# Turning the next expert's rows inside the first product, and normalising attention's first batch in halves

**Profile.** The page is one execution under the profiler, slowest core; times in us unless marked ns, Lnnn a source line. Parts: engine busy times, 40 slices in busy tenths (PEclk is TensorE's granted clock), DMA queues, the critical chain, the costliest instruction groups (busy, mean ns, idle before and its releaser), DMA issues.

```text
span 2984.9 us, 75805 instructions
## 1 busy us (share of the span) xinstructions
PE 2836.4 (95%) x32180; PEld 1818.0 (61%) x32180; DVE 1670.7 (56%) x3922; ACT 1169.5 (39%) x2019; POOL 470.0 (16%) x331
## 2 busy tenths in 40 slices
PE   6999999999999499996999999999999999999978
PEld 5787878777777377774444454544545445454458
DVE  4676767676666222223566546665466654656532
ACT  3343434333433100003555535555355553555422
POOL 1333333334433301110000000000000000000012
PEclk9999999999999799998999999999999999999979
DMA  4333332323332322204000001000010000000214
GB/s 122 75 71 78 67 65 48 64 49 70 60 67 49 124 80 89 88 17 115 1 1 1 1 1 43 1 8 6 1 43 1 5 2 1 29 1 2 71 44 162
DMA packets 356991, 135.79 MB, mean 45 GB/s; under 512 B 286553, under 2 KB 344772, under 8 KB 356656
## 3 DMA queue, kind: packets, MB, share of 16 engines
q1 hardware_dynamic: 337776, 98.85, 14.8%
q10 hardware_dynamic: 13120, 20.97, 2.1%
q0 software_dynamic: 5760, 11.12, 1.1%
HBM read 79.58 MB, written 55.28 MB: 45 GB/s over the span
## 4 chain that ended last, share of the span: by engine, by line
PE 53%; DVE 1%; DMA 0%; ACT 0%; issue 0%; POOLq 0%; POOL 0%; DVEq 0%; ACTq 0%
PE at_ring L1894 17%; PE at_mix L1931 16%; PE at_ring L1850 9%; PE at_ring L1857 4%; PE at_ring L1863 4%; PE m_bank L1264 1%; PE m_bank L1276 1%; PE at_ring L1836 0%; PE at_ring L1829 0%; PE at_ring L1823 0%; DMA at_x_ln<-x 0%; PE m_bank L1250 0%; ACT m_hid L1189 0%; DVE at_row L1631 0%; DVE at_bn L1590 0%
## 5 line engine op out<-in xcount | busy, mean ns | idle before, releaser
L1514 ACT ACTIVATE at_E<-at_ring,at_ntop 128x1024 f32<-128x1024 f32 x512 | 571.0, 1115 | 722.4 <-DVE at_ntop L1613 722.3
L1613 DVE TENSOR_REDUCE at_ntop<-at_ring 128x1 f32<-128x1024 f32 x512 | 603.1, 1220 | 245.4 <-PE at_ring L1894 245.4
L1894 PE MATMUL at_ring<-m_rows,at_K 64*128 64x512 f32 x2048 | 510.3, 617 | 3.0 <-ACT at_E L1514 2.6
L1931 PE MATMUL at_mix<-at_E,at_Vs 128*64 128x512 f32 x2048 | 495.9, 605 | 0.0
L1894 PEld LDWEIGHTS at_ring<-m_rows,at_K 64*128 64x128 f32 x2048 | 176.7, 186 | 331.1 <-issue 167.4
L1850 PEld LDWEIGHTS at_ring<-m_w,m_w 128*128 128x128 f32 x1016 | 174.3, 191 | 203.7 <-issue 189.7
L1850 PE MATMUL at_ring<-m_w,m_w 128*128 128x256 f32 x1016 | 288.3, 407 | 0.6 <-ACT m_w L1496 0.6
L1931 PEld LDWEIGHTS at_mix<-at_E,at_Vs 128*64 128x64 f32 x2048 | 124.2, 136 | 181.2 <-issue 156.8
L1620 DVE RECIPROCAL at_rsum<-at_esum 128x2 f32<-128x2 f32 x256 | 42.2, 165 | 273.2 <-ACT at_E L1514 268.9
L486 ACT ACTIVATE dl_Y<-dl_low 128x1024 f32<-128x1024 f32 x32 | 32.8, 1025 | 348.9 <-PE dl_low L786 348.9
L1857 PEld LDWEIGHTS at_ring<-m_w,m_w 128*128 128x128 f32 x1016 | 148.8, 191 | 10.4
(11 more groups left out here) (222 smaller groups left out, 4052.8 us busy)
## 6 DMA issues: line engine op xcount, KB each, us to landing
dl_g_blocks<-dl_G SPq DMA_DIRECT2D x64, 256.0 KB, 4.0
m_w<-L_ffn_W ACTq DMA_DIRECT2D x10, 1024.0 KB, 6.4
m_w<-L_ffn_w ACTq DMA_DIRECT2D x10, 1024.0 KB, 6.4
dl_t_blocks<-dl_TB SPq DMA_DIRECT2D x32, 256.0 KB, 2.2
slots<-dl_empty SPq DMA_DIRECT2D x25, 260.0 KB, 2.9
m_w<-L_ffn_W SPq DMA_DIRECT2D x6, 1024.0 KB, 10.2
m_w<-L_ffn_w SPq DMA_DIRECT2D x6, 1024.0 KB, 9.4
m_rows<-slots SPq DMA_DIRECT2D x8, 650.0 KB, 4.2
```

Source lines behind the costliest of these rows:

```text
L1514: act.activation(E[:, i], ring[(2 * g + h) % 3][:].rearrange("p i s -> p (i s)"), ACT.Exp, bias=ntop[:, i:i + 1], accum_out=esum[:, i:i + ...
L1613: dve.tensor_reduce(ntop[:, i:i + 1], ring[(2 * g + h) % 3][:].rearrange("p i s -> p (i s)"), AX.X, ALU.max, negate=True).then_inc(ntop_ok, 1)
L1894: last = pe.matmul(ring[(2 * g + h) % 3][:, q], K[HEAD[h], n % 2, t * P:(t + 1) * P], Q[HEAD[h], n % 2, q * 512:(q + 1) * 512], start=True ...
L1931: last = pe.matmul(mix[HEAD[h], q], Vs[:, i], E[:, i, q * 512:(q + 1) * 512], start=(t == 0), stop=(t == TB - 1))
```

**Old kernel.**

- time, median of 3 runs (lowest, highest): 2991.15 us (2988.02, 2993.56)
- profiled execution: its own time, its span: 2986.71 us, 2984.9 us
- PE busy: 2836.4 us (95%)
- DVE busy: 1670.7 us (56%)
- ACT busy: 1169.5 us (39%)
- mean granted TensorE clock: 0.978
- first experts' products and turns: about 1046 to 1346 us of the span
- attention's entry, to its first scores: about 1353 to 1383 us of the span

**Computes.**

```python
# first experts, e = 0..7, ein[e] = the (at most) 640 normalised rows routed to e
h = jax.nn.relu(jnp.einsum('ecd,edf->ecf', ein, W1))      # d = 256, f = 1024
eout = jnp.einsum('ecf,efd->ecd', h, W2)
...
# second layer's attention, on _layernorm(x, axis=-1)
q = jnp.einsum('bsd,hpd->bhsp', x, q_w) + q_b
k = jnp.einsum('bsd,hpd->bhsp', x, k_w) + k_b
v = jnp.einsum('bsd,hpd->bhsp', x, v_w) + v_b
```

**Patch.** First experts: in blocks 5, 7, 9 and 11 of the first product the tiles 0 to 3 of the next expert are turned and copied, one after each block; tile 4 is turned after the product. `rowsT` has two halves, used by alternate experts. Attention: the first batch is loaded in four transfers of two tiles with a semaphore each; VectorE takes the statistics of five tiles, then normalises the first four, then does the other three and the second half. ScalarE takes the root in two halves, after one square root of `eps`. TensorE turns the first four tiles, waits for the weights, and turns the other four after the second projection. Later batches are as before.

```diff
@@ -941,6 +941,8 @@
     biased = b1 is not None
...
     NB = len(blocks)
+
+    turn_at = {} if biased else {2 * j + 5: j for j in range(nrow - 1)}
     on_act = NB if biased else NB // 2
...
     held = []
@@ -958,7 +960,7 @@
         w2 = [w[:].rearrange("p (f d) -> p f d", d=D) for w in hand.w2]
...
         rowsN = sb("rowsN", [rp, nrow, D])
-        rowsT = sb("rowsT", [P, KD, cap])
+        rowsT = sb("rowsT", [P, 2, KD, cap])
         hid = sb("hid", [P, FT, cap])
...
         if biased:
@@ -1028,17 +1030,17 @@
                 dve.tensor_scalar(rowsN[:, j], here[:, 0:D], here[:, D:D + 1], here[:, D + 1:D + 2],
...
-            def turned(e):
-                for j in range(nrow):
-                    dve.wait_ge(rT_ps, e * nrow + j + 1)
-                    if e:
-                        dve.wait_ge(h_ps, e * NB)
-                    dve.tensor_copy(rowsT[:, :, j * rp:(j + 1) * rp],
-                                    bank[j % 2][:, 0:KD * rp].rearrange("p (k t) -> p k t", k=KD)).then_inc(rT_ok, 1)
+            def turned(e, j):
+                dve.wait_ge(rT_ps, e * nrow + j + 1)
+                if e >= 2:
+                    dve.wait_ge(h_ps, (e - 1) * NB)
+                dve.tensor_copy(rowsT[:, e % 2, :, j * rp:(j + 1) * rp],
+                                bank[j % 2][:, 0:KD * rp].rearrange("p (k t) -> p k t", k=KD)).then_inc(rT_ok, 1)
...
                 normalise_row(0, j)
-            turned(0)
+            for j in range(nrow):
+                turned(0, j)
             for e in range(E_N):
...
                 if not biased:
@@ -1052,10 +1054,13 @@
                                           0.0, None, ALU.max).then_inc(h_dve, 1)
...
                             normalise_row(e + 1, todo.pop(0))
+                        if e + 1 < E_N and n in turn_at:
+                            turned(e + 1, turn_at[n])
                 for j in todo:
                     normalise_row(e + 1, j)
-                if e + 1 < E_N:
-                    turned(e + 1)
+                for j in range(nrow if e + 1 < E_N else 0):
+                    if j not in turn_at.values():
+                        turned(e + 1, j)
                 for j in range(nrow):
...
                     if e >= 2:
@@ -1066,17 +1071,17 @@
...
         def _(pe):
-            def turn_rows(e):
-                for j in range(nrow):
-                    pe.wait_ge(rN_ok, e * nrow + j + 1)
-                    if e * nrow + j >= 2:
-                        pe.wait_ge(rT_ok, e * nrow + j - 1)
-                    for k in range(KD):
-                        last = pe.transpose(bank[j % 2][:, k * rp:(k + 1) * rp],
-                                            rowsN[:, j, k * P:(k + 1) * P], ident[0:rp, 0:rp])
-                    last.then_inc(rT_ps, 1)
-
-            turn_rows(0)
+            def turn_row(e, j):
+                pe.wait_ge(rN_ok, e * nrow + j + 1)
+                if e * nrow + j >= 2:
+                    pe.wait_ge(rT_ok, e * nrow + j - 1)
+                for k in range(KD):
+                    last = pe.transpose(bank[j % 2][:, k * rp:(k + 1) * rp],
+                                        rowsN[:, j, k * P:(k + 1) * P], ident[0:rp, 0:rp])
+                last.then_inc(rT_ps, 1)
+
+            for j in range(nrow):
+                turn_row(0, j)
             for e in range(E_N):
...
                 pe.wait_ge(rT_ok, (e + 1) * nrow)
@@ -1090,11 +1095,14 @@
                         pe.wait_ge(h_dve if n % 2 else h_act, at // 2 - 1)
...
                         product = pe.matmul(bank[2 + n % 4][:, 0:half], w1[u][:, k, f * P:(f + 1) * P],
-                                            rowsT[:, k, q * half:(q + 1) * half],
+                                            rowsT[:, e % 2, k, q * half:(q + 1) * half],
                                             start=(k == 0), stop=(k == KD - 1))
                     product.then_inc(h_ps, 1)
-                if e + 1 < E_N:
-                    turn_rows(e + 1)
+                    if e + 1 < E_N and n in turn_at:
+                        turn_row(e + 1, turn_at[n])
+                for j in range(nrow if e + 1 < E_N else 0):
+                    if j not in turn_at.values():
+                        turn_row(e + 1, j)
                 for j in range(nrow):
...
                     if at >= 2:
@@ -1325,6 +1333,7 @@
         mv = sb("mv", [P, TB, 2])
...
         std = sb("std", [P, TB])
+        warm = sb("warm", [P, 1])
         rstd = sb("rstd", [P, TB])
...
         Q = hand.rows[:].rearrange("p (u s) -> p u s", u=2)
@@ -1357,6 +1366,7 @@
         s_ps, ntop_ok, e_ok, rsum_ok, vs_ok, c_ps, ct_ok = map(
...
         o_ps, y_ok = sem("o_ps"), sem("y_ok")
+        first_in = [sem(f"first_in{i}") for i in range(4)]
         gate_in, once_ok, numbered, sent = map(sem, ("gate_in", "once_ok", "numbered", "sent"))
...
             sem, ("m_stats", "m_moments", "m_std_ok", "m_rstd_ok", "xm_ok", "mt_ps", "mt_ok", "lg_ps", "lg_ok"))
@@ -1418,7 +1428,8 @@
...
         def _(sp):
-            sp.dma_start(x_ln[:], x_t[0]).then_inc(x_in, 16)
+            for i in range(4):
+                sp.dma_start(x_ln[:, 2 * i:2 * i + 2], x_t[0][:, 2 * i:2 * i + 2]).then_inc(first_in[i], 16)
             sp.dma_start(hand.cst[:], consts[:, 0:C_ALL]).then_inc(ident_in, 16)
...
             sp.dma_start(b_k[:], bk.rearrange("(a p) -> p a", p=P), allow_slow_non_contiguous=True).then_inc(bias_in, 16)
@@ -1487,9 +1498,10 @@
...
         def _(act):
-            def root(b):
-                act.wait_ge(moments, TB * (b + 1))
-                act.activation(std[:], mv[:, :, 1], ACT.Sqrt, bias=eps[:, 0:1]).then_inc(std_ok, 1)
+            def root(b, first=0, n=TB):
+                act.wait_ge(moments, TB * b + first + n)
+                act.activation(std[:, first:first + n], mv[:, first:first + n, 1], ACT.Sqrt,
+                               bias=eps[:, 0:1]).then_inc(std_ok, 1)
...
                 act.wait_ge(xT_ps, TB * b + j + 1)
@@ -1538,9 +1550,12 @@
                 act.activation(ex[:, 0:n], shifted[:, 0:n], ACT.Exp).then_inc(ex_ok, 1)
...
             act.wait_ge(eps_ok, 1)
-            root(0)
-            for j in range(TB):
-                keep_turned(0, j, bank[j][:, 0:KD * P])
+
+            act.activation(warm[:], eps[:], ACT.Sqrt)
+            for first in (0, TB // 2):
+                root(0, first, TB // 2)
+                for j in range(first, first + TB // 2):
+                    keep_turned(0, j, bank[j][:, 0:KD * P])
             act.wait_ge(bq_ok, 1)
...
                 keep_chunk(0, i, bank[i][:, 0:CH])
@@ -1585,16 +1600,18 @@
         @block.vector
...
             def statistics(b, j):
-                if j == 0:
-                    dve.wait_ge(x_in, 16 * (b + 1))
+                if b == 0 and j % 2 == 0:
+                    dve.wait_ge(first_in[j // 2], 16)
+                if b > 0 and j == 0:
+                    dve.wait_ge(x_in, 16 * b)
                 dve.bn_stats(bn[:, j], x_ln[:, j]).then_inc(stats, 1)
...
-            def inverse_root(b):
-                dve.wait_ge(std_ok, b + 1)
-                dve.reciprocal(rstd[:], std[:]).then_inc(rstd_ok, 1)
-                dve.wait_ge(rstd_ok, b + 1)
+            def inverse_root(done, first=0, n=TB):
+                dve.wait_ge(std_ok, done)
+                dve.reciprocal(rstd[:, first:first + n], std[:, first:first + n]).then_inc(rstd_ok, 1)
+                dve.wait_ge(rstd_ok, done)
...
                 since(dve, xT_ps, TB * b)
@@ -1724,10 +1741,16 @@
             dve.wait_ge(once_ok, 3)
...
                 dve.memset(reset[n][:, :, 0:1], 0.0).then_inc(once_ok, 1)
-            for j in range(TB):
+            half = TB // 2
+            for j in range(half + 1):
                 statistics(0, j)
-            inverse_root(0)
-            for j in range(TB):
+            inverse_root(1, 0, half)
+            for j in range(half):
+                normalise(0, j)
+            for j in range(half + 1, TB):
+                statistics(0, j)
+            inverse_root(2, half, half)
+            for j in range(half, TB):
                 normalise(0, j)
...
             for j in range(TB):
@@ -1779,7 +1802,7 @@
                     if a == STATS:
...
                     if a == NORM and t == 1:
-                        inverse_root(b + 1)
+                        inverse_root(b + 3)
                         normalise(b + 1, 0)
...
                         normalise(b + 1, t)
@@ -1933,11 +1956,15 @@
                 last.then_inc(c_ps, 1)
...
             pe.wait_ge(ident_in, 16)
-            for j in range(TB):
+            half = TB // 2
+            for j in range(half):
                 turn(0, j, bank[j][:, 0:KD * P])
...
             for i in range(TB):
-                pe.wait_ge(xT_ok, TB)
+                if i == 2:
+                    for j in range(half, TB):
+                        turn(0, j, bank[j][:, 0:KD * P])
+                pe.wait_ge(xT_ok, max(2 * (i % 4) + 2, i + 1) if i < 4 else TB)
```

**After the run.** New time over old: 0.9979, so close to no change.

The changed kernel took 2985.29 us (median of 17 runs, 2981.90 to 2990.98) against 2991.47 us for the kernel before (17 runs beside them): a ratio of 0.9979, 95% interval 0.9971 to 0.9986, so 6.2 us less, between 4 and 9. Measured again later, the same pair gave 0.9980 (0.9971 to 0.9988). The changed kernel's profiled execution took 2988.9 us with a span of 2987.1 us, longer than the span of 2984.9 us before. The reason lies ahead of the change: the first experts' first transpose starts at 1053.66 us here and at 1045.63 us before, and over the ten traces of this study that start varies from 1045.35 to 1053.66 us while the code ahead of it is the same. Spans are therefore compared stretch by stretch.

A forecast was written before the change was run, and what follows sets the result against it. TensorE was taken to bound both the expert boundaries and attention's entry. 4.3 us saved over seven boundaries, with 0.5 us lost at the entry, gave 3.8 us saved: 2987.3 us, range 2983.0 to 2992.0 us.

The forecast's parts named there:

- The likeliest of the three outcomes: Whole kernel: time within 0.2% of the kernel before, chance 0.67; faster by over 0.2% 0.26, slower 0.07.
- The waits between transposes vanish: Seven expert boundaries: TensorE's waits for VectorE's copies, 6.7 us over 16 waits, 0.96 us a boundary, should vanish.
- The block of transposes had hidden the last activation: Before an expert's second product: exposed last activation, 0.67 us late in the last expert, charged at 0.35 us a boundary.
- The transposes themselves stay as they are: Expert boundaries: only the waits go, the transposes stay; net 0.6 us a boundary, 4.3 us over seven.
- The first projection comes earlier, and is bound by the key weights: Attention's entry: first projection moves from 1369.42 us to about 1367.8 us, gaining 1.6 us; key weights land near 1366.5 us.
- the split load: Attention's entry: three further issues ahead of the key weights may add up to 1.2 us.
- The four tiles turned behind the second projection: Attention's entry: the second half of the transposes sits behind the projection and takes about 1.9 us.
- The full clock comes no earlier: Attention's entry: TensorE idles between first transposes and weights, so full clock, before at 1374 us, may come no earlier, or later.
- the sign of the entry: Attention's entry as a whole: 0.5 us lost, between 2.5 us gained and 2 us lost.

**Why the prediction was right on the experts and wrong on attention's entry.**

The forecast was 3.8 us saved, 2987.3 us, in a range of 2983.0 to 2992.0 us; the kernel took 2985.29 us, 6.2 us less than before. Direction and range held. The likeliest of the three outcomes, within 0.2%, was missed narrowly: 0.9979, whose interval (0.9971 to 0.9986) lies on both sides of that bound.

**The main cause.** In the traces 4.4 us are saved at the boundaries between the first experts, where TensorE waits less and its transposes overlap better, and 2.2 us at attention's entry, most of it TensorE's clock; the code behind the entry, which the change leaves alone, took 0.7 us more. That makes 5.8 us, beside 6.2 us in the times. The experts' stretch, from their first transpose to the issue of attention's load, went from 307.16 to 302.80 us with the whole change and from 307.16 to 302.52 us with the experts' half alone, and stayed at 307.22 us with attention's half alone.

**The waits between transposes vanish: right, but priced too high.** TensorE waited 6.7 us in 16 waits for VectorE's copies of the turned tiles, and the forecast divided them by the seven boundaries, 0.96 us each. Two of the 16, 0.8 us, belong to the first expert's own tiles, which the change leaves in a block, so a boundary had only 0.85 us. With four tiles spread through the first product TensorE waited just those 0.8 us.

**The block of transposes had hidden the last activation: right, but priced too low.** The forecast charged 0.35 us a boundary for it; it came to 0.46 us. With the fifth tile moved inside as well, the wait was 0.68 us and the time from one expert's second product to the next one's 0.22 us longer, just what that tile's transposes had covered.

**The transposes themselves stay as they are: this the forecast missed, and it made up for the other two.** The waits alone would have given 0.39 us a boundary (0.85 less 0.46), not the 0.6 us forecast. But in a block broken by waits the ten transposes held TensorE for 1.58 us a boundary, and spread out for 1.26 us, because between the matmuls of a product a pair costs only 0.22 us. Less 0.09 us by which the products' matmuls took longer, 0.62 us were saved a boundary. For the seven boundaries 4.3 us was forecast and 4.4 us came; that it agrees so closely is in part luck.

**The first projection comes earlier, and is bound by the key weights: right, with too low a price for the split load.** It moved from 16.63 us to 15.29 us after the load's issue, 1.3 us for 1.6 us forecast, and its wait was for the key weights' transfer. Splitting x cost those weights 1.4 us where at most 1.2 us was forecast: with x in one transfer and all else as changed, the projection came at 13.89 us. The four tiles turned behind the second projection, priced at 1.9 us, took 1.28 us, as the full clock came at their start; with x in one transfer, where they ran at the low clock, they took 1.71 us.

**The full clock comes no earlier: this step failed.** The forecast held that TensorE's idling before the weights would bring the full clock no earlier, or later, and put the entry at 0.5 us lost; it was 0.5 us gained at the first scores and 2.2 us at the third (41.63 us before, 39.46 us after, counted from the load). The granted clock reached 1.00 19.2 us after the load instead of 21.4 us, although TensorE idled between the first transposes and the weights, so of the projections' matmuls only the first 8 ran at the low clock (3.78 us), and the next 16 took 3.72 us. And a fall of the clock that the forecast left out, though it was in the trace of before, went away: the second scores had taken 3.51 us at 0.50, and took 1.99 us at 1.00, behind the same wait of 2.64 us. That is 1.5 of the 2.2 us. So the sign of the entry came out wrong: the sooner rise and the missing fall gave back time where the forecast counted on none.

**Is that gain the new order's?** Not as an addition. With attention's code as before and only the experts changed, the entry took 38.96 and 39.09 us in two traces, because the clock rose 15.5 and 15.7 us after the load and the projections' 24 matmuls took 5.42 us, where the kernel before needed 7.76 and 7.84 us. With only attention's half it took 38.82 us. Each half alone takes off 2.5 to 2.8 us there, both together 2.2 us. In times on one chip, the experts' half alone took 0.9975 (0.9967 to 0.9984) of the kernel before and the whole change 0.9980 (0.9971 to 0.9988), so attention's half adds no gain that can be measured to the other. That it does nothing else for the entry is not shown: with all eight tiles turned before the weights, the stretch from the first projection to the first scores was 0.6 us shorter than with the change (13.68 us against 14.25 us), so the order does matter there; but the third scores came no sooner (39.37 us), since the clock fell at the second.

The point of the rise moves with what TensorE did before, but not simply. Counted from the end of the last second product (7.1 us ahead of attention's load in both kernels), the clock had fallen 4.5 us later before and 2.1 us later with the experts' half alone, and rose at 28.4 us and 22.6 us. Here are the stretches of full and of low clock up to that rise, in the kernel before and with the experts' half alone (start, end and length in us, busy us of PE, PEld, DVE, ACT and POOL, then the granted clock, DMA share, GB/s):

```profile
1053.40:1350.20 296.80, 285.73 (x1216) 224.28 (x1215) 75.03 (x174) 27.57 (x63) 38.84 (x40) 1.00 0.19 61
1350.40:1374.10 23.70, 8.33 (x27) 7.09 (x28) 7.31 (x31) 5.61 (x12) 0.25 (x1) 0.50 0.88 265
```
```profile
1059.20:1349.20 290.00, 284.12 (x1217) 223.67 (x1215) 73.70 (x174) 27.55 (x63) 38.45 (x40) 1.00 0.19 63
1349.40:1369.70 20.30, 3.25 (x16) 3.27 (x16) 7.31 (x31) 3.89 (x8) 0.30 (x2) 0.50 0.68 222
```

The full clock lasted 297.0 us in all three traces with the experts as before and 290.1 us in all six with four tiles turned inside: 6.8 us less, where their work had become 4.4 us shorter. So with the whole change the clock fell 4.7 us ahead of attention's load instead of 2.5 us, and as the low stretch lasted 23.9 us in both, it rose 2.2 us sooner: that part of the gain at the entry follows from the experts' half. With either half alone the low stretch was shorter, 20.5 us, and no run here shows why.

The Trainium skill, page "TensorE: Matmul & The Clock Gate", section "Part 1: The HAM clock gate (the "warmup" mystery)", says that the gate knows two rates only and judges activity on a schedule that runs free of the kernel. On the two rates the traces agree: 0.50 or 1.00 wherever a window does not span a change. A free-running schedule fits that the rise after the first experts' first transpose was not fixed, 7.4 to 8.4 us in nine traces and 10.2 us in the tenth. But it would not by itself make attention's entry repeat within 0.2 us in each of three kernels, as it did; whether these would separate with more traces stays open.

One part of attention's half did what it could without being the bound. ScalarE's table load, 1.28 us, stood between the last statistics and the first square root (1362.78 us before); it now runs at 1356.46 us, under the load of x. The Trainium skill, page "ScalarE activation tables: per-element evaluation and per-set limits", section "What a function is on this engine", gives 1283 ns for such a load, and the trace agrees. That is one part of what brought the first transposes from 12.4 to 7.2 us after the load, 5.2 us sooner where the forecast had some 5 us; what released them now was the transfer of the constants, which hold the identity that a transpose needs. TensorE then waited 6.1 us for the weights.

**What to carry to other kernels.**

When work is moved out from between two stages, look at what it was hiding and charge that: here 0.85 us of one wait became 0.46 us of another, and the second was already to be seen in the last iteration, which never had the moved work. Divide a sum of waits only by the places where they stand: two of the 16 were not at a boundary. Where a stage waits for several transfers of one queue, find the last one it needs before making the first come sooner: here splitting the first delayed the last. A gain of one or two microseconds in a stretch in which TensorE's clock changes level belongs to no edit until each half has been run alone and the stretch read again.

**What the runs showed of the hardware that was not expected.**

- The same instructions of attention's entry took 41.63 and 41.58 us, or 38.96 and 39.09 us, by when the clock rose, and what differed was only the stretch ahead of them: an edit of the experts, 4.6 us there, was worth 2.5 us more in a later stage.
- A wait of 2.64 us was followed by 3.3 to 3.6 us for eight matmuls, most of it at a granted clock of 0.50, in four kernels and by 1.99 us at 1.00 in three others, and the two outcomes did not mix within a kernel profiled twice.
- Four transfers of 256 KB instead of one of 1024 KB moved the landing of the key weights, the second transfer of 1024 KB behind x on the same queue, by 1.4 us, although they were issued only 0.8 us later (6.89 us against 6.10 us after the load). With the load split and the edit elsewhere they once landed 1.2 us sooner than that, which no run explains.
- Code ahead of the change, the same in all, ended up to 8.3 us apart in ten traces, more than the change is worth.
